# Router logits of a top-2 LoRA layer: computed beside the output projection, or in the stage behind it

**Trace summary.** The page is one execution under the profiler, slowest core; times in us unless marked ns, Lnnn a source line. Parts: engine busy times, 40 slices in busy tenths (PEclk is TensorE's granted clock), DMA queues, the critical chain, the costliest instruction groups (busy, mean ns, idle before and its releaser), DMA issues.

```text
span 4050.2 us, 46447 instructions; the slowest of 8 cores (4020.9 to 4050.2 us)
## 1 busy us (share of the span) xinstructions
PE 3230.0 (80%) x13333; PEld 1183.9 (29%) x13476; DVE 1252.8 (31%) x1974; ACT 862.8 (21%) x1476; POOL 663.9 (16%) x543
## 2 busy tenths in 40 slices
PE   4776698778998998899899866653899997999950
PEld 3555243322222222222222211110344442444420
DVE  1000100135555655555555244441100002111123
ACT  1222000004343444444334421110000000000000
POOL 1111000000000000000000023333222212444425
PEclk7999799977677777777667787876899997999975
DMA  7999544610000000000000222115555536677637
GB/s 230 282 291 279 164 135 133 186 52 11 6 1 14 6 6 14 6 6 1 14 6 6 62 73 73 61 41 175 157 152 154 157 106 220 199 207 212 203 109 181
DMA packets 451825, 444.91 MB, mean 110 GB/s; under 512 B 22640, under 2 KB 403697, under 8 KB 451570
## 3 DMA queue, kind: packets, MB, share of 16 engines
q1 hardware_dynamic: 348658, 341.19, 29.0%
q10 hardware_dynamic: 102928, 100.75, 7.9%
HBM read 340.08 MB, written 100.73 MB: 109 GB/s over the span
## 4 chain that ended last, share of the span: by engine, by line
PE 57%; DVE 8%; issue 5%; POOL 4%; DMA 4%; SPq 1%; ACT 1%; DVEq 0%; POOLq 0%; ACTq 0%
PE pf L155 23%; PE sS L155 11%; PE rb L155 9%; PE a L155 7%; DVE racc L630 4%; PE po L155 3%; DMA res2d<-r2scr 2%; POOL x2g L1064 2%; POOL tmpf L1054 1%; DVE tmpf L1054 1%; POOL tmpo L1231 1%; PE sS L655 1%; PE pss L155 1%; PE psq L155 1%; DMA mrow<-mtmp 1%
## 5 line engine op out<-in xcount | busy, mean ns | idle before, releaser
L155 PE MATMUL pf<-x2h,wqf 128*128 128x512 bf16 x4012 | 904.9, 381 | 10.6 <-DVE hs L1414 6.2
L630 DVE TENSOR_REDUCE racc<-sS 128x1 f32<-128x512 f32 x1024 | 682.2, 689 | 491.1 <-PE sS L155 480.2
L778 ACT ACTIVATE probs<-rb 128x512 bf16<-128x512 f32 x1024 | 540.3, 597 | 742.8 <-PE rb L155 742.2
L155 PEld LDWEIGHTS pf<-x2h,wqf 128*128 128x128 bf16 x4096 | 396.8, 98 | 506.5 <-issue 40.6
L155 PE MATMUL sS<-kT,qT 64*128 64x512 bf16 x1024 | 476.8, 484 | 74.7 <-DVE racc L630 37.7
L155 PE MATMUL pk<-xbf,wk_bf 128*128 128x256 bf16 x2048 | 264.9, 283 | 139.2 <-ACT xbf L368 58.2
L155 PE MATMUL a<-probs,V 128*65 128x512 bf16 x1024 | 366.2, 483 | 0.0
L1439 POOL CAST wqf<-wstgf 128x1024 bf16<-128x1024 f32 x256 | 264.5, 1040 | 594.5 <-DMA wstgf<-wbT 448.1
L1505 DVE SCALAR_TENSOR_TENSOR res2c<-pf,bB_sb,x2h 128x1024 bf16<-128x1024 f32 x64 | 82.2, 1284 | 865.3 <-PE pss L155 749.8
L155 PE MATMUL rb<-qT,kT 64*128 64x512 bf16 x1024 | 340.5, 475 | 0.2
L590 POOL CAST wo_bf<-wstgo 128x1024 bf16<-128x1024 f32 x16 | 16.6, 1040 | 1727.8 <-DMA wstgo<-woT 1727.8
(11 more groups left out here) (107 smaller groups left out, 1748.0 us busy)
## 6 DMA issues: line engine op xcount, KB each, us to landing
wstgf<-wbT SPq DMA_DIRECT2D x256, 512.0 KB
xstg<-xrot SPq DMA_DIRECT2D x128, 512.0 KB
xscr<-xbf ACTq DMA_DIRECT2D x128, 256.0 KB, 5.3
xvb<-xscr SPq DMA_DIRECT2D x128, 256.0 KB, 2.7
outT<-outst ACTq DMA_DIRECT2D x64, 512.0 KB, 5.5
xqb<-xscr SPq DMA_DIRECT2D x32, 512.0 KB, 3.5
xq<-xscr SPq DMA_DIRECT2D x32, 512.0 KB, 3.5
x2scr<-x2g ACTq DMA_DIRECT2D x32, 512.0 KB, 2.8
```

What stands on the lines that cost most here:

```text
L155: return lambda e: e.matmul(o, l, r, start=st, stop=sp, skip_group_check=True)
L630: e.reduce_max(d, srd, AX.X, negate=True),
L778: e.activation(d, srd, AF.Exp),
```

**Old kernel.**

| what | value |
|---|---|
| time, two runs | 4033.32 and 4208.17 us, median 4120.74 us |
| the profiled execution | 4051.74 us |
| its span, slowest core | 4050.2 us |
| busy share PE, VectorE, ScalarE, GpSimd | 80%, 31%, 21%, 16% |
| mean DMA traffic | 110 GB/s |
| granted TensorE clock, by core | 0.817 to 0.830 |

**Computes.**

```python
# x: (4, 4096, 4096); D = 4096; 8 heads of 64; 8 experts of rank 16
x = _layernorm(x + attention(x))          # q, k, v, softmax, then out @ Wo.T
xf = x.reshape(-1, 4096)
logits = xf @ W_router.T                  # (tokens, 8)
probs = softmax(logits)
topk_p, topk_i = top_k(probs, 2)
combine = sum(one_hot(topk_i, 8) * (topk_p / sum(topk_p)))
h = einsum('nd,erd->ner', xf, A_stack)    # 8 x 16 = 128 rows
h = h * combine[..., None]
lora_out = einsum('ner,eor->no', h, B_stack) * 2.0
x = _layernorm(x + xf @ W_base.T + b_base + lora_out)
```

**Patch.** The router matmuls leave the fourth stage, and with them their PSUM buffer, the copy of the logits and the DRAM scratch `rlgscr`. The number of jobs emitted per chunk goes from three to two. In the applies of quarters 0 to 2, GpSimd does every multiply and VectorE every add; those of quarter 3 alternate as before. In the fifth stage each half runs 64 router matmuls on `x2h` into `pf[0]` ahead of its LoRA matmuls, and VectorE copies 8 x 1024 logits to SBUF; the router weights are loaded at the head of the fifth stage. The top-2 work is the same instructions in the same place.

```diff
-                            for _ in range(3):
+                            for _ in range(2):
                                 if opend:
                                     opend.pop(0)()
...
-                            def mk_apply(mc=mc):
+                            def mk_apply(mc=mc, qg=qg):
                                 def f():
                                     ti = mc % 2
-                                    e1 = "POOL" if mc % 2 == 0 else "DVE"
-                                    e2 = "DVE" if mc % 2 == 0 else "POOL"
-                                    t1 = s.op(e1,
+                                    t1 = s.op("DVE" if qg == 3 and mc % 2
+                                              else "POOL",
...
-                                    t2 = s.op(e2,
+                                    t2 = s.op("POOL" if qg == 3 and mc % 2
+                                              else "DVE",
...
-                            def mk_rtr(qg=qg, mc=mc):
-                                def f():
-                                    t = s.op("PE", mm(
-                                        prt.ap()[0:8, 0:512],
-                                        wr_bf2[:, mc * 8: mc * 8 + 8],
-                                        x2g[:, mc * 512: mc * 512 + 512],
-                                        mc == 0, mc == NDC - 1),
-                                        waits=x2gR[mc].rd() + wrR2.rd() +
...
-                    s.op("ACT", lambda e: e.dma_start(rlgscr.ap(), rlg_sb[:]),
-                         waits=list(rlg_toks), dma="sca")
...
+            small_load(wr_bf, wrR,
+                       wrT.ap().rearrange("(c p) n -> p c n", p=128), 8)
...
+                    for dc in range(NDC):
+                        for sub in range(2):
+                            last = s.op("PE", mm(
+                                pf[0].ap()[0:8, sub * 512: sub * 512 + 512],
+                                wr_bf[:, dc * 8: dc * 8 + 8],
+                                x2h[:, dc * 1024 + sub * 512:
+                                    dc * 1024 + sub * 512 + 512],
+                                dc == 0, dc == NDC - 1),
+                                waits=(w0 if dc == 0 and sub == 0 else []) +
+                                wrR.rd() + x2hR[dc].rd(),
+                                tok=(dc == NDC - 1 and sub == 1))
...
+                    tlg = s.op("DVE", lambda e, d=lg8[:],
+                               srd=pf[0].ap()[0:8, 0:1024]:
+                               e.tensor_copy(d, srd), waits=[last] + lg8R.wr())
```

More of the change, by code:

```diff
@@ L189, in build_program @@
     r2scr = nc.dram_tensor("r2scr", [D, T], BF16, kind="Internal")
-    rlgscr = nc.dram_tensor("rlgscr", [8, 2048], F32, kind="Internal")
     xscr_r = xscr.ap().rearrange("(c p) t -> p c t", p=128)
@@ L909, in build_program @@
                 tmpfR = [Res(), Res()]
[L910 to L924, removed]
                 with nc.psum_tensor("po0", [128, 512], F32) as po0, \
@@ L931, in build_program @@
                      nc.psum_tensor("pbc0", [128, 512], F32) as pbc0, \
-                     nc.psum_tensor("pbc1", [128, 512], F32) as pbc1, \
-                     nc.psum_tensor("prt", [8, 512], F32) as prt:
+                     nc.psum_tensor("pbc1", [128, 512], F32) as pbc1:
                     po = [po0, po1, po2]
@@ L938, in build_program @@
                     pbcR_ = [Res(), Res()]
-                    prtR = Res()
                     opend = []
@@ L1143, in build_program @@
             brR = Res()
+            wr_bf = sbP("wr_bf", [128, 32 * 8], BF16)
+            wrR = Res()
             hs = sbP("hs", [128, 1024], BF16)
             hsR = Res()
-            ce2 = [sbP("ce%d" % i, [128, 1024], BF16) for i in range(2)]
-            ceR2 = [Res(), Res()]
+            ce = sbP("ce", [128, 1024], BF16)
+            ceR = Res()
             lgt = sbP("lgt", [128, 64], F32)
@@ L1163, in build_program @@
             cmTR = Res()
-            lg8 = sbP("lg8", [8, 2048], F32)
+            lg8 = sbP("lg8", [8, 1024], F32)
             lg8R = Res()
@@ L1248, in emit_apply @@
                     outstR[ri].did_read(two)
[L1249 to L1253, removed]
+                for th in range(2):
+                    for g in range(8):
+                        tl = s.op("SP", lambda e, th=th, g=g: e.dma_start(
+                            x2h.ap().rearrange("p (c n) -> p c n", c=32)[
+                                :, 4 * g:4 * g + 4, :],
+                            x2scr_r[:, 4 * g:4 * g + 4,
+                                    th * 1024: th * 1024 + 1024]),
+                            waits=[tk for j in range(4)
+                                   for tk in x2hR[4 * g + j].wr()] +
+                            x2scrR[2 * th].rd() + x2scrR[2 * th + 1].rd(),
+                            dma=("sc" if g % 2 else "ld"))
+                        for j in range(4):
+                            x2hR[4 * g + j].did_write(tl)
+                    w0 = pfR[0].wr()
+                    last = None
+                    for dc in range(NDC):
[9 more added lines that the diff above has]
+                                tok=(dc == NDC - 1 and sub == 1))
+                    pfR[0].did_write(last)
+                    wrR.did_read(last)
+                    for dc in range(NDC):
+                        x2hR[dc].did_read(last)
+                    tlg = s.op("DVE", lambda e, d=lg8[:],
+                               srd=pf[0].ap()[0:8, 0:1024]:
+                               e.tensor_copy(d, srd), waits=[last] + lg8R.wr())
+                    pfR[0].did_read(tlg)
+                    lg8R.did_write(tlg)
+                    w0 = pfR[0].wr()
+                    last = None
+                    for dc in range(NDC):
+                        for sub in range(2):
+                            last = s.op("PE", mm(
+                                pf[0][:, sub * 512: sub * 512 + 512],
+                                ar_bf[:, dc * 128: dc * 128 + 128],
+                                x2h[:, dc * 1024 + sub * 512:
+                                    dc * 1024 + sub * 512 + 512],
+                                dc == 0, dc == NDC - 1),
+                                waits=(w0 if dc == 0 and sub == 0 else []) +
+                                arR.rd() + x2hR[dc].rd(),
+                                tok=(dc == NDC - 1 and sub == 1))
+                    pfR[0].did_write(last)
+                    arR.did_read(last)
+                    for dc in range(NDC):
+                        x2hR[dc].did_read(last)
+                    t_loraA = last
@@ L1256, in emit_top2 @@
                                   lambda e, o=pf[1].ap()[0:128, 0:8],
-                                  i=lg8[:, th * 1024 + qc * 128:
-                                        th * 1024 + qc * 128 + 128],
+                                  i=lg8[:, qc * 128: qc * 128 + 128],
                                   idn=id32[0:8, 0:8]: e.transpose(o, i, idn),
@@ L1373, in emit_top2 @@
                     cmTR.did_read(tex)
-                    tce = s.op("DVE", lambda e, d=ce2[th][:],
+                    tce = s.op("DVE", lambda e, d=ce[:],
                                srd=pf[1].ap()[0:128, 0:1024]:
-                               e.tensor_copy(d, srd),
-                               waits=[tex] + ceR2[th].wr())
+                               e.tensor_copy(d, srd), waits=[tex] + ceR.wr())
                     pfR[1].did_read(tce)
-                    ceR2[th].did_write(tce)
@@ L1380, in build_program @@
[L1380 to L1413, removed]
@@ L1414, in build_program @@
+                    ceR.did_write(tce)
+                    ths = s.op("DVE", lambda e, d=hs[:], a=pf[0][:], b=ce[:]:
                                e.tensor_tensor(d, a, b, ALU.mult),
-                               waits=[t_loraA] + ceR2[th].rd() + hsR.wr())
+                               waits=[t_loraA] + ceR.rd() + hsR.wr())
                     pfR[0].did_read(ths)
-                    ceR2[th].did_read(ths)
+                    ceR.did_read(ths)
                     hsR.did_write(ths)
```

**Effect.** Change in run time: -1.7%.

| | before | after |
|---|---|---|
| time, median of all runs | 4109.02 us (10 runs) | 3993.72 us (11 runs) |
| profiled execution | 4051.74 us | 3992.84 us |
| span by core in it | 4020.9 to 4050.2 us | 3905.5 to 3991.3 us |

The ratio of the two kernels is 0.983, 95% interval 0.9791 to 0.9869: 1.7% faster. In some executions of either kernel one die shows a lower granted clock and the time is longer: the medians in the table hold such executions too, while all ratios and intervals, and the cores picked out of a profile, leave them out.

What follows compares the result with a forecast made beforehand. The prediction took a zigzag between engines, with router matmuls waiting for applies, to bound the fourth stage. From about 4042 us, -100 (fourth stage) - 2 (logits' trip) + 34 (fifth stage) gave 3974 us, 3925 to 4025 us 8 times in 10.

Steps and rivals of the forecast that it cites:

- without them TensorE runs ahead: Fourth stage: with the router matmuls gone, TensorE no longer waits for the applies; 100 us saved in three quarters.
- The router matmuls stand in TensorE's order ahead of the next projection and wait for the applies.: Fourth stage, TensorE: 97 router matmuls are 47.8 us busy behind 118.9 us of idle time.
- 81 us a quarter instead of 114.7, or 100 us saved.: Fourth stage, quarters with applies: 55 us, 17 us and some 9 us make 81 us; 100 us saved in three.
- 2.7 us a chunk: Fourth stage: estimated time of a chunk with two applies, GpSimd 2.3 us, VectorE 2.1 us, plus semaphores; 20.5 chunks, 55 us.
- the applies in the loop stay serial: Fourth-stage rival: each multiply waits for the add before; 4.5 us a chunk, 118 us a quarter, about 4086 us; no own chance.
- Keeps its alternation and gains almost nothing: Tail after the last quarter of the fourth stage: applies still alternate between engines, so almost no time is saved.
- About 17 us a half, 34 us: Fifth stage: added router matmuls and the logits copy before `pf[0]` is reused cost about 17 us a half, 34 us.
- The 2 or 3 us for the logits' trip through DRAM: After the last quarter: dropping the logits' trip through DRAM saves 2 or 3 us, entered as -2 in the sum.

**Which step of the prediction failed, and why its number came out.**

The forecast was 68 us off 4042 us, 1.7%; measured is 1.7% (1.3 to 2.1%). The number came out, the mechanism did not. **The step that failed** is the wait from which the whole saving was drawn: the prediction had the router matmuls hold up TensorE and put all of its 100 us on their leaving ("without them TensorE runs ahead"), with no term of its own for the other edit, the new split of the applies. The runs showed otherwise: with the router moved alone the fourth stage shortened by 63 us, some 33 us came back behind it, and the time showed no clear change (ratio 0.9883, 0.9735 to 1.0032); with the split alone, all router matmuls left in place, the stage shortened by 76 us, nothing came back, and the ratio was 0.9821 (0.9721 to 0.9921).

**Main cause.** The normalization of a finished quarter (32 applies, a multiply and an add each) runs between the projections of the next one and sets the quarter's length. On one core, from the broadcast to the last apply it took 94 to 96 us a quarter before and 56 us after; the rest of a quarter (14 us before, 17 after) and the statistics in front hardly changed. So a quarter fell from 114.7 to about 79.5 us, and the fourth stage by 388.7 - 282.8 = 106 us. What brings the time down in the end is giving GpSimd every multiply and VectorE every add: this edit alone gave as much as the whole change.

**"The router matmuls stand in TensorE's order ahead of the next projection and wait for the applies."** True: three quarters held 103.5 us of idle time in front of them. But the gain does not hang on this. Moved alone, with the applies still alternating, the router freed 63 us (with it went the step from three jobs a chunk to two, which no run separates from it); on top of the split it freed 30 us (312.5 to 282.8). The two gains overlap, because both shorten the same loop: VectorE waits for TensorE, TensorE for an apply, an apply for the other engine.

**"81 us a quarter instead of 114.7, or 100 us saved."** Measured 79.5 us, and 106 us saved. The number held; its inner sum did not. It took GpSimd's 1.16 us a multiply as the bound, with VectorE beside it, and spread two applies over every chunk. Measured is 56 / 32 = 1.75 us an apply, close to 1.16 + 0.69 = 1.85 us, a multiply and an add one after the other. The timelines of VectorE and of GpSimd in the changed kernel, core 3, show it (three applies from the add at 2394.32 to the one at 2399.52 us, 1.73 us each):

```profile
2394.32 1.57 DVE L1046 TENSOR_TENSOR x2g<-tmpf,bbc 128x512 bf16<-128x512 f32 x1 [0.46 <-POOL tmpf L1035]
2395.81 0.74 DVE L981 SCALAR_TENSOR_TENSOR res<-po,bo_sb,xq 128x512 bf16<-128x512 f32 x1
2396.47 1.93 DVE L1046 TENSOR_TENSOR x2g<-tmpf,bbc 128x512 bf16<-128x512 f32 x2
2398.32 0.74 DVE L981 SCALAR_TENSOR_TENSOR res<-po,bo_sb,xq 128x512 bf16<-128x512 f32 x1
2399.52 1.57 DVE L1046 TENSOR_TENSOR x2g<-tmpf,bbc 128x512 bf16<-128x512 f32 x1 [0.46 <-POOL tmpf L1035]
```

```profile
2392.80 2.54 POOL L1035 TENSOR_TENSOR tmpf<-res,abc 128x512 f32<-128x512 bf16 x2 [0.75 <-DVE x2g L1046]
2396.09 1.16 POOL L1035 TENSOR_TENSOR tmpf<-res,abc 128x512 f32<-128x512 bf16 x1 [0.75 <-DVE x2g L1046]
2398.00 2.54 POOL L1035 TENSOR_TENSOR tmpf<-res,abc 128x512 f32<-128x512 bf16 x2 [0.75 <-DVE x2g L1046]
```

The add that starts at 2394.32 while GpSimd is in its second multiply (up to 2395.34) ends at 2395.89, 0.55 us behind the multiply's end; an add by itself takes 0.69 us. In three quarters the adds average 1147 ns beside GpSimd and 693 ns with GpSimd out of the applies. The residual instruction, which reads one operand from PSUM, averages 742 to 750 ns in all of them, so it is not lengthened beside a multiply. The Trainium skill, SBUF — State Buffer, section "SBUF: two separate sides", states the rule: a VectorE instruction with two SBUF inputs and a GpSimd instruction that reads SBUF exclude each other for a whole instruction. The trace agrees to within some 0.15 us an instruction, by the numbers just given. The prediction's 2.7 us a chunk was too slow for a pair that overlaps and too short for two full applies (3.5 us); with 20.5 chunks it gave 55 us, and 32 applies at 1.75 us are 56. That the two meet is chance, and the forecast's size rests on it.

**The way to slower: "the applies in the loop stay serial".** They do stay nearly serial, 1.75 us an apply, and yet the time fell. The rival erred in counting two applies for each of 20.5 chunks, 41 in place of 32, and in adding the 0.75 us of the residual instruction, which runs under the multiply.

**The tail.** "Keeps its alternation and gains almost nothing": from the broadcast to the last apply it takes 65 us in the changed kernel. With multiply and add both on VectorE it took 48 us.

**"About 17 us a half, 34 us" paid in the fifth stage.** Mechanism right, size a little high: 169.2 - 155.2 = 14 us in the first half and 1052.2 - 1037.4 = 15 us in the second. The 2 or 3 us for the logits' trip through DRAM were not measured apart; what there is of them lies in the 14. In the second, the old LoRA pass began with matmuls of up to 634 ns and ended with 379 ns (granted clock 0.50 in its first 4 us and 1.00 later, that is 1.2 and 2.4 GHz) and took 16.19 us; now the router pass takes that slow start (16.00 us) and the LoRA pass behind it takes 13.76, with a copy of about 2 us between. With router and LoRA matmuls taken chunk by chunk nothing was gained (172.7 us in the first stretch, against 169.2): the arrival of `x2h` had only some 5 us to spare.

**The sum.** Over the marked stretches a median core gains 1581.3 - 1504.2 = 77 us; the time, that of the slowest core, fell by 0.017 x 4042 = 69 us. In the two profiled executions the gap arises in the attention stage, which the change does not touch: the slowest core after ended it at 2252.8 us, the same core before at 2228.7 us, and the cores' spans spread over 86 us instead of 29. The spread does not come with the change: in other executions of the kernel before, whose cores' spans alone are on record, the cores lay between 42 us (4000.5 to 4042.3) and 82 us (3987.7 to 4069.8) apart. The profile of before that the prediction read was an even one.

**What to carry to other kernels.**

Price the parts of a combined change one at a time: here, on top of the split, moving the router frees 30 us in one stage and pays 29 in the next, and the small edit beside it makes the gain. When VectorE and GpSimd share an elementwise job on SBUF operands, add their times instead of taking the larger (1.75 us an apply here, not 1.16), and look for VectorE work that reads PSUM to put beside GpSimd's. A matmul that consumes a fresh result does not only wait itself: it holds up the independent matmuls behind it in TensorE's order (103.5 us of idle time in three quarters here).

**What the runs showed of the hardware that was not expected.**

VectorE adds of 128x512 with two SBUF operands: 693 ns without a multiply beside them, 1147 ns on average and up to 1569 ns beside GpSimd multiplies; GpSimd's multiplies grew from 1159 to 1247 ns. A multiply of the same operands took 1.16 us on GpSimd and 0.68 us on VectorE, and GpSimd's help bought about 5 us a quarter (79.3 us with it, 84.8 without).

TensorE's granted clock in the three quarters with applies, on core 3 (us, PE busy, PEld busy, VectorE busy, ScalarE busy, GpSimd busy, then the clock), before and after:

```profile
2348.00:2693.00 345.00, 228.94 (x684) 54.12 (x683) 150.41 (x220) 64.48 (x102) 114.32 (x96) 0.81 0.19 63
```

```profile
2372.00:2609.00 237.00, 160.99 (x588) 44.40 (x587) 186.46 (x216) 64.14 (x102) 118.32 (x96) 0.95 0.28 91
```

It was 0.92 with the split alone and 0.80 with the router moved alone. PE's busy share hardly differs: 66% before, 68% after, 72% with the split alone, 67% with the router moved alone. How much of the gain the clock gave was not separated.
